# A state-space, attention and feed-forward tower: S4 tables on one engine, two sequence chunks ahead of the flow, the last layer in halves

### What is the reference?

```python
# S4 token mixer: K is (32 rows, 256 positions, 256)
dtA = A * dt[:, None]; dA = (1.0 + dtA / 2) / (1.0 - dtA / 2)
V = exp(log(dA)[:, :, None] * arange(256))
h = 2.0 * einsum('chn,hnl->chl', C * B[None], V).real
# RWKV block on h
k, v, r = split(layernorm(h, g1, b1) @ W_tm, 3)        # each mixed with the previous position
y = wkv(time_decay, time_first, k, v)                  # a recurrence along the 256 positions
a = h + sigmoid(r) * y
xn = layernorm(a, g2, b2)
kk = (xn @ W_cm) * cmk4 + xp4 * (1.0 - cmk4)           # xp: a, one position back
rr = sigmoid(xn * cmr + xp * (1.0 - cmr))
a = a + rr * (square(relu(kk)) @ W_cp)
h = layernorm(h + a)
# feed-forward, ternary weights
f = silu(h @ w1.T * s1) * (h @ w2.T * s2)
f = gelu(f @ h1.T * sh1)
f = gelu(f @ h2.T * sh2)
out = layernorm(h + f @ w3.T * s3)
```

### What does the change do?

- The tables of all four chunks are built on VectorE, none on GpSimd. The doublings of `pw` and `zb`, the squares of the modes and the two groups of modes are interleaved, so that a dependent operation does not follow directly; `zb` starts from the weighed inputs of 4 columns and is doubled itself, and the separate `sh` is gone. The exponentials and roots of all chunks come first.
- Pieces of the tables of chunk n stand between the steps of the chunks before it.
- `RING` is 3 instead of 2, the large load of `wcs` comes 4 tiles later, and ScalarE's looks through the tiles stand elsewhere. ScalarE fills `wdec`, and copies an S4 result in 4 operations instead of 8.
- Ahead of the branch only chunk 2's first norm and product are left; its recurrence stands behind the flow's first product, and the order of unit 0 is written out in `first_unit`.
- The last layer of the last unit is computed in two parts of 256 columns, one for each chunk, and the output norm goes chunk by chunk.

The diff, cut to its core:

```diff
-RING = 2
+RING = 3
...
-                if i == 9:
+                if i == 13:
...
             def opening():
 
-                exponentials(slice(QM, QX))
-                for n in range(2):
-                    if n:
-                        eng.wait_ge(modes, 2)
-                        shifts(1, 1, shifts_done)
-                    eng.wait_ge(shifts_done, n + 1)
-                    eng.wait_ge(ld_c, 16)
-                    if n == 1:
-                        did(coefficients(n, n, 0))
-                    coefficients(n, n, 1).then_inc(s4_pool, 1)
-                    eng.wait_ge(s4_pool, n + 1)
-                    if n == 0:
-                        constant_tables()
-                for n, i in ((2, 0), (3, 1)):
-                    if n >= 2:
-                        eng.wait_ge(s4_pe.sem, s4_pe.value("tok1", n - 2))
-                    blocks(n, i)
-                    shifts(n, i)
-                    did(coefficients(n, i, 0))
-                    coefficients(n, i, 1).then_inc(s4_pool, 1)
+                eng.wait_ge(w_nz, 17)
...
-                checks(8)
+                checks(9)
...
                 a_x(0, 0)
+                checks(1)
                 tables(LN_EXP)
...
                 a_prev(0, 0)
-                checks(2)
+                checks(7)
                 a_decay(0, 0)
...
+                a_prev(3, 1)
+                tables(LN_EXP)
+                b_rstd(2, 0)
+                tables(GELU)
+                gelu(1, 3, 4)
+                b_tanh_r(2, 0)
+                gelu(1, 5)
+                tables(LN_EXP)
+                a_exp(3, 1)
+                tables(GELU)
+                a_tanh_r(3, 1)
+                a_tanh_y(3, 1)
+                gelu(1, 6, 7)
+                b_sq3(2, 0)
+                b_sq(3, 1)
+                b_prev(3, 1)
+                tables(LN_EXP)
+                b_rstd3(2, 0)
+                b_rstd(3, 1)
...
+            def products(kind, n, size):
+
+                old, new, w = table(kind, n, size)
+                e = size if kind == "pw" else R * size // NB
+                zr, zi = (power(n, ri, e).unsqueeze(1).unsqueeze(3).broadcast_to(list(old.shape)) for ri in range(2))
+                after(kind)
+                if e == R:
+                    eng.wait_ge(s4_vec, 2 * n + 1)
+                elif kind == "zb":
+                    after("Z")
+                going(eng.tensor_tensor(new, old, zr, ALU.mult))
+                ended(kind, eng.tensor_tensor(w, old, zi, ALU.mult))
+
+            def squared_halves(n, e):
...
+            def sums(kind, n, size, done=None):
+
+                _, new, w = table(kind, n, size)
+                sign = kind == "zb"
+                after(kind)
+                going(eng.tensor_tensor(new[:, 0], new[:, 0], w[:, 1], ALU.add if sign else ALU.subtract))
+                ins = eng.tensor_tensor(new[:, 1], new[:, 1], w[:, 0], ALU.subtract if sign else ALU.add)
+                if done is None:
+                    ended(kind, ins)
+                else:
+                    ins.then_inc(done, 1)
+
+            def first_power(n):
...
+            def begun(n):
+
+                first_power(n)
+                weigh(n)
+                products("pw", n, 1)
+                weighed(n)
+                sums("pw", n, 1)
+                products("pw", n, 2)
+                sums("pw", n, 2)
+
+            def fours(n):
+
+                products("pw", n, 4)
+                sums("pw", n, 4)
+
+            def eights(n):
+
+                products("pw", n, 8)
+                sums("pw", n, 8)
+
+            def low_weights(n):
+
+                square_products(n, R)
+                products("zb", n, 4)
+                square_sum(n, R)
+                sums("zb", n, 4)
+
+            def mid_weights(n):
+
+                square_products(n, 2 * R)
+                products("zb", n, 8)
+                square_sum(n, 2 * R)
+                sums("zb", n, 8)
+
...
+            begun(0)
+            fours(0)
+            eights(0)
+            products("pw", 0, 16)
+            finished("pw", 0)
+            low_weights(0)
+            mid_weights(0)
+            eng.memset(flag[:, NPIECE + 1:NPIECE + 2], 0.0).then_inc(tables_near, 1)
+            products("zb", 0, 16)
+            finished("zb", 0)
 
...
-                eng.wait_ge(ffn_pe.sem, ffn_pe.value("y7", u))
+                if u == NU - 1 and i == 1:
+                    eng.wait_ge(last_pe.sem, last_pe.value("z", 0))
+                else:
+                    eng.wait_ge(ffn_pe.sem, ffn_pe.value("y7", u))
                 for h in range(CT):
+                    b, s = (2 + i, h) if u == NU - 1 else (2 + h, i)
                     res = hres[:, UNITS[u][i], h]
-                    eng.scalar_tensor_tensor(res, bank[2 + h][:, i * TOK:(i + 1) * TOK], col("s3", h), res, ALU.mult,
+                    eng.scalar_tensor_tensor(res, bank[b][:, s * TOK:(s + 1) * TOK], col("s3", h), res, ALU.mult,
                                              ALU.add).then_inc(*ffn_vec.step(f"y{i}{h}"))
...
             def opening():
 
-                blocks(1, 1)
+                begun(1)
                 o_sum()
-                doubles(1, 1, 1, 2)
+                fours(1)
                 o_center()
+                constant_tables()
+                eights(1)
+                products("pw", 1, 16)
                 a_center(0, 0)
                 o_sum_sq()
-                doubles(1, 1, 3)
-                eng.wait_ge(ld_prm, 16)
+                finished("pw", 1)
                 o_norm()
+                low_weights(1)
                 a_norm(0, 0)
-                doubles(1, 1, 4, done=s4_vec)
-                eng.wait_ge(constants, CT)
+                mid_weights(1)
                 o_mix()
+                products("zb", 1, 16)
+                finished("zb", 1)
                 for j in (1, 2, 0):
                     a_mix(0, j)
                 wkv_max(0, 0)
+                begun(2)
                 wkv_sum(0, 0)
+                fours(2)
                 wkv_bb(0, 0)
-                a_center(1, 1)
+                eights(2)
                 wkv_new(0, 0)
                 wkv_aa(0, 0)
                 wkv_gap(0, 0)
@@ -1481,53 +1534,130 @@
                 wkv_val(0, 0)
                 o_state()
                 wkv_res(0, 0)
+                a_center(1, 1)
+                products("pw", 2, 16)
                 b_center(0, 0)
+                finished("pw", 2)
                 a_norm(1, 1)
                 b_norm(0, 0)
+                low_weights(2)
                 for j in (1, 2, 0):
                     a_mix(1, j)
                 wkv_max(1, 1)
+                b_relu(0, 0)
+                mid_weights(2)
                 wkv_sum(1, 1)
...
+                begun(3)
                 b_center3(0, 0)
                 b_center(1, 1)
+                fours(3)
+                a_center(2, 0)
...
+                eights(3)
                 b_relu(1, 0)
+                products("pw", 3, 16)
+                finished("pw", 3)
                 b_relu(1, 1)
-                a_mix(2, 1)
+                low_weights(3)
                 b_relu(1, 2)
-                a_mix(2, 2)
+                mid_weights(3)
                 b_relu(1, 3)
+                products("zb", 3, 16)
+                finished("zb", 3)
                 b_xx(1, 1)
                 b_res(1, 1)
+                b_center3(1, 1)
+                a_norm(2, 0)
+                b_newton3(1, 1)
+                b_result(1, 1)
+                a_mix(2, 1)
+                a_mix(2, 2)
                 a_mix(2, 0)
-                b_center3(1, 1)
-                gather_flag()
+
+            def first_unit():
+
+                def gates(*tiles):
+                    for m in tiles:
+                        c_gate(0, m)
+
+                a_sum(3)
+                gates(0, 1)
                 wkv_max(2, 0)
-                b_newton3(1, 1)
-                set_flag()
-                b_result(1, 1)
+                gates(2, 3, 4)
+                a_center(3, 1)
+                gates(5, 6, 7)
                 wkv_sum(2, 0)
+                a_sum_sq(3)
                 wkv_bb(2, 0)
+                a_norm(3, 1)
                 wkv_new(2, 0)
                 wkv_aa(2, 0)
                 wkv_gap(2, 0)
+                wkv_out(2, 0)
+                wkv_val(2, 0)
+                wkv_res(2, 0)
...
+            last_unit(stages)
+            c_res(NU - 1, 0)
+            d_sum(CH - 2, 0)
+            d_center(CH - 2, 0)
+            d_sum_sq(CH - 2, 0)
+            c_res(NU - 1, 1)
+            d_sum(CH - 1, 1)
+            d_out(CH - 2, 0)
+            d_center(CH - 1, 1)
+            d_sum_sq(CH - 1, 1)
+            d_out(CH - 1, 1)
 
 
...
+            def c_y_chunk(i, m, lows):
+
+                u = NU - 1
+                if m == 0 and i == 0:
+                    eng.wait_ge(ffn_act.sem, ffn_act.value("g25", u))
+                if i == 0:
```

(264 more changed lines are left out.)

371 lines of the change are left out of this document (161 added, 210 removed).

### What did one profiled run look like?

The page is one execution under the profiler, slowest core; times in us unless marked ns, Lnnn a source line. Parts: engine busy times, 40 slices in busy tenths (PEclk is TensorE's granted clock), DMA queues, the critical chain, the costliest instruction groups (busy, mean ns, idle before and its releaser), DMA issues.

```text
span 447.4 us, 5972 instructions; the slowest of 8 cores (442.0 to 447.4 us)
## 1 busy us (share of the span) xinstructions
PE 317.0 (71%) x2262; PEld 257.4 (58%) x2262; DVE 295.1 (66%) x504; ACT 187.1 (42%) x346; POOL 215.2 (48%) x238
## 2 busy tenths in 40 slices
PE   0005644733059358599477999999999999999982
PEld 0003624622038236477455788888888878888860
DVE  1999999997979997485578977866433662011016
ACT  1440425018141443795453841648114345336322
POOL 6873069999999980000014530354214185544320
PEclk9999965695558789999668999999999999999996
DMA  7367003000000229315001431053312136443001
GB/s 167 129 230 282 3 0 96 0 4 0 0 0 1 77 100 314 123 48 186 5 3 51 136 97 48 19 171 117 119 47 96 47 96 207 145 142 117 0 1 47
DMA packets 11376, 38.81 MB, mean 87 GB/s; under 512 B 1360, under 2 KB 1872, under 8 KB 11344
## 3 DMA queue, kind: packets, MB, share of 16 engines
q0 software_dynamic: 6048, 22.02, 15.7%
q1 hardware_dynamic: 4864, 16.13, 10.8%
q10 hardware_dynamic: 432, 0.23, 0.4%
HBM read 37.33 MB, written 1.05 MB: 86 GB/s over the span
## 4 chain that ended last, share of the span: by engine, by line
PE 49%; DVE 32%; ACT 8%; DMA 6%; issue 4%; SPq 0%; DVEq 0%
PE wide L1653 38%; PE bank L1653 11%; DMA st<-w_ffn 4%; ACT xw L627 2%; DVE tz L1040 2%; DVE pw L1039 2%; ACT st L583 2%; DMA EX<-a_re 2%; DVE EN L1023 1%; DVE pw L1042 1%; ACT L575 1%; DVE Z L1025 1%; DVE e L1207 1%; DVE xn L1182 1%; DVE e L1225 1%
## 5 line engine op out<-in xcount | busy, mean ns | idle before, releaser
L413 POOL TENSOR_TENSOR G<-gt,G 128x512 fp32r<-128x512 f32 x32 | 42.0, 1312 | 105.5 <-DVE G L1358 87.4
L1653 PE MATMUL wide<-G,ring 128*128 128x512 f32 x256 | 61.8, 397 | 0.0
L1653 PE MATMUL wide<-H,ring 128*128 128x512 f32 x256 | 61.7, 397 | 0.0
L1653 PEld LDWEIGHTS wide<-H,ring 128*128 128x128 f32 x256 | 48.1, 188 | 10.1
L1653 PEld LDWEIGHTS wide<-G,ring 128*128 128x128 f32 x256 | 48.0, 188 | 10.2 <-DVE gt L1353 0.2
L482 POOL DMA_DIRECT2D ring<-w_ffn x40 | 22.5, 567 | 53.9 <-PE wide L1653 53.5
L583 ACT ACTIVATE st<-st 128x1024 uint16<-128x1024 uint16 x22 | 29.3, 1342 | 34.5 <-DMA st<-w_ffn 34.5
L1653 PE MATMUL bank<-kk,wcs 128*128 128x256 f32 x128 | 34.0, 414 | 12.5 <-DVE kk L1307 12.5
L1653 PE MATMUL wide<-hx,ring 128*128 128x512 f32 x128 | 35.0, 433 | 5.3 <-issue 4.4
L1653 PE MATMUL bank<-mean_w 128*128 128x256 bf16 x56 | 8.9, 340 | 39.1 <-DVE pw L1042 39.1
L1653 PEld LDWEIGHTS bank<-kk,wcs 128*128 128x128 f32 x128 | 26.1, 207 | 18.0 <-DVE kk L1307 14.1
(11 more groups left out here) (241 smaller groups left out, 696.2 us busy)
## 6 DMA issues: line engine op xcount, KB each, us to landing
ring<-w_ffn POOLq DMA_DIRECT2D x40, 512.0 KB, 3.7
st<-w_ffn SPq DMA_DIRECT2D x22, 512.0 KB, 4.7
wcs<-w_cs SPq DMA_DIRECT2D x1, 2048.0 KB, 10.4
W<-w_ffn POOLq DMA_DIRECT2D x2, 512.0 KB, 6.1
out<-hres SPq DMA_DIRECT2D x4, 256.0 KB, 2.0
W_tm<-w_tm SPq DMA_DIRECT2D x1, 768.0 KB, 7.2
cin<-c_in SPq DMA_DIRECT2D x1, 516.0 KB, 8.6
bm<-b_ri ACTq DMA_DIRECT2D x1, 129.0 KB, 4.2
```

Of the source, the lines that this page charges most:

```text
L413: eng.tensor_tensor(split_to(u, i, 1), gt[:, i % 2, 0:width(u)], split_to(u, i, 0), ALU.subtract).then_inc(*ffn_pool.step(f"l{i}"))
L1653: return eng.matmul(out_, w, x, start=start, stop=stop, **kws)
```

### How fast was the old version?

| | |
|---|---|
| time, median of 3 runs (lowest to highest) | 449.28 us (448.38 to 451.34) |
| profiled execution, span of the slowest core (core 4) | 447.4 us |
| spans of the eight cores | 442.0 to 447.4 us |
| TensorE busy | 317.0 us, 71% |
| VectorE busy | 295.1 us, 66% |
| ScalarE busy | 187.1 us, 42% |
| GpSimd busy | 215.2 us, 48% |

### What happened to the run time?

Faster: a run takes 5.2% less time than it did.

| | before | after |
|---|---|---|
| time, median | 449.35 us (4 runs, 448.38 to 451.34) | 426.62 us (4 runs, 426.11 to 427.7) |
| ratio, with its 95% interval | | 0.9484 (0.9452 to 0.9516) |
| profiled execution: own time and span of the slowest core | span 447.4 us | 427.7 us, 425.9 us |
| VectorE busy | 295.1 us | 270.8 us |
| GpSimd busy | 215.2 us | 91.2 us |

What follows compares the result with a forecast made beforehand. The prediction took VectorE's order to bound the time up to the flow's start at 227 us, and TensorE from 243 to 345 us. From 449.3 it took 26 us for the opening and 2 for the tail: 421 us, range 406 to 437.

Steps and rivals of the forecast that it cites:

- The cause: Opening: with tables gone from GpSimd, VectorE's inflation should go, such as a 512-element normalisation at 2.39 us against 0.69.
- The start of the flow, 201 us: Opening: 188 us of VectorE work including the load, plus 13 us of waits; flow starts near 201, 26 us earlier.
- The tables of chunk 0: Opening: tables with squares counted at about 21 us of VectorE time a chunk, 83 us for four.
- Exponentials and roots: Opening: estimated at 14 us of VectorE work after the 9 us load.
- The working for one table: Opening: largest doubling step 3.9 us, steps halve, so a `pw` table costs some 9.5 us and `zb` as much.
- The waits, 13 us: Before the flow: waits for ScalarE and TensorE stay, 13 us; VectorE idled 9 us from 200 to 219 us.
- I count that even: Unit 0: chunk 2's recurrence, about 10 us more VectorE work, fits the spare 37 us; first products no longer stop.
- The tail: After the last product, 13 us: hides chunk 2's norm, 3 us less, of which the halved products return 1.
- The way to the other side: Opening and unit 0: moved tables, tile-look waits and TensorE stalls eat the gain, about 455 us; slower given 0.04.

### Why was the prediction right, but for two steps that fell and a sum that evened out?

The forecast was 421 us (406 to 437), faster; measured were 426.6. That it came so near is partly luck: errors of 10 and 14 us went against each other.

**The cause was right.** It said that GpSimd's table work inflates VectorE's instructions, that this would go, and that VectorE can then build all four tables and still be earlier. The main cause of the measured gain is that: GpSimd's instructions hold up VectorE's beside them, mostly those on two SBUF operands but also scalings and copies of one, and the change takes GpSimd's tables out of the first half. VectorE's busy time ahead of the flow fell from 186.5 to 153.8 us although it builds two more chunks of tables. The kernel before, with only GpSimd's tables of chunks 2 and 3 left out, took 415.25 us instead of 451.03, its flow starting 34 us earlier; the changed kernel with 50 products of about 2 us put onto GpSimd took 499.7 us instead of 426.6, and while the products ran 50 of VectorE's instructions grew by 80 us together. The prediction did not name the third tile buffer as a source; with two again the ratio stays at 0.948.

**The start of the flow, 201 us, was mis-sized: it was 191.** The sum had 9 us for the load, 179 us of VectorE work and 13 us of waits. Measured were 8 us for the load, 154 us busy and 29 us of waits. The durations were added up as they stand in rows, but neighbouring instructions that don't depend on each other overlap: those of the changed opening add up to 179 us and cover 154. The tables of chunk 0 were counted at 21 us; their 48 instructions add up to 21.0 us, but take 18.5 (18.0 to 36.5 us of the trace). Exponentials and roots were counted at 14 us; they add up to 13.9 and take 9.5. The working for one table was loose besides: steps that halve from 3.9 us add up to less than 7.8, not 9.5; measured are steps of 3.8, 2.2, 1.4 and 1.0 us, so the short ones do not halve. The waits, 13 us, had been taken from one idle stretch, though the kernel before idles 40.5 us ahead of its flow, of which the load is 9.1; 29 us of waits after are hardly fewer than those 31. The first recurrence alone waits 5.6 us for ScalarE, which stands 8.9 us for a weight tile whose transfer was issued right behind the 2 MB load of `wcs`, and then looks through three tiles.

**"I count that even" failed.** Chunk 2's recurrence was to go into VectorE's 37 spare us of unit 0 without cost. Unit 0 became 14 us longer, with VectorE busy 87 of 132 us: spare time was there, but not where TensorE waits. Ahead of the flow the recurrence met a mostly idle GpSimd; inside unit 0 it and chunk 3's steps meet GpSimd's subtractions for the low parts, and a scaling in a norm that takes 0.74 us took 5.03 with TensorE waiting behind it. With those subtractions cut to 8 columns unit 0 took 121.8 us instead of 132.5, and the kernel 2.6% less. With the recurrence cut to one position it took 126.3 us. Being held up there is not new. The timeline of VectorE before, with two last steps of chunk 2's recurrence and the scaling in its second norm:

```profile
235.42 1.82 DVE L1251 SCALAR_TENSOR_TENSOR e<-e 128x512 f32<-128x512 f32 x1
...
239.07 1.58 DVE L1262 SCALAR_TENSOR_TENSOR e<-rw,e 128x512 f32<-128x512 f32 x1
...
259.21 3.26 DVE L1290 TENSOR_SCALAR xn<-xn,prm 128x256 f32<-128x256 f32 x2
```

But TensorE waited only 2.8 us in unit 0 then, and 14.0 after the change: in the new order it stands behind such instructions. The mechanism that the forecast had named for the opening was not carried into the stretch to which the work was moved. Moving it was right all the same: put back ahead of the gates, it made the kernel 1.2% slower than the change, since a product then waits 10.8 us for a gate, VectorE's product in the first layer, that stands behind the recurrence.

**The tail, counted at 3 us less with 1 returned by the halved products, failed.** Chunk 2's norm was to be hidden behind the last layer. The tail is 12.3 us instead of 12.7 (on all eight cores 12.2 to 12.4 instead of 12.7 to 13.7), the layer is 0.8 us longer, and with the last layer whole the ratio is 0.947, the same as the change's. The trace shows where the overlap ends. VectorE after the last product of the flow, in the changed kernel:

```profile
413.64 0.88 DVE L1412 SCALAR_TENSOR_TENSOR hres<-wide,prm,hres 128x256 f32<-128x256 f32 x2
...
415.30 0.43 DVE L1204 TENSOR_TENSOR hs<-rs 128x256 f32<-128x256 f32 x1 [0.32 <-ACT rs L505]
...
416.68 0.69 DVE L1427 SCALAR_TENSOR_TENSOR hres<-hres,rs 128x512 f32<-128x512 f32 x1
417.29 0.68 DVE L1419 TENSOR_TENSOR hres<-hres,bank 128x512 f32<-128x512 f32 x1
```

The sum of squares of chunk 2 is ready only at 413.55 us, as the last layer ends (413.60 us), so the rest of chunk 2's norm (415.30 to 417.3 us) is not hidden: it runs between chunk 3's sum and its centring at 417.29, whose mean was there at 415.7. Whether it would help to put the centring ahead of that norm was not tried.

**The terms together.** Start 10 us earlier than forecast, unit 0 14 later, the end about 2: the forecast of 421 came near the 426.6 because the first error went against the other two, which is luck.

**The way to the other side**, 455 us by long waits behind the tile looks and TensorE stalling in unit 0, was half seen: both exist, a wait of 5.6 us behind the looks and 14 us of TensorE's waits in unit 0, but the gain ahead of the flow is 36 us.

### What carries over to other kernels?

Look for VectorE instructions that are as long as the GpSimd instruction beside them: there GpSimd's help costs the engine it relieves, and moving the work onto VectorE can be the faster way. Where work is moved to another stretch, price it by what runs on GpSimd there, and on what waits for its end, not by the spare share of its engine. Durations of instructions that overlap, as VectorE's neighbours do here, must not be added; take busy time.

### What did the runs show that had not been expected?

One VectorE instruction can be held by several GpSimd instructions in a row. In unit 0 the chain of waits has VectorE in one 0.41 us scaling from 288.34 to 292.05 us, across two subtractions of 1.27 us and the issues of transfers between them. Which of these held it was not taken apart. And the price came in whole GpSimd instructions: with 50 products of some 2 us on GpSimd (107 us of its time), 50 of VectorE's instructions, short ones too, were held for 1.6 us each on average, and VectorE's busy time grew by 81 us.

A wait of TensorE can also cost more than its length: behind the wait of 4.27 us in unit 0 the mean granted clock was 0.66 and 0.70 for some 5 us, and eight products took 3.06 us that took 1.89 at full clock.
